# Joining two products of an expert network on TensorE: one pass for the first product of tile q+2 and the second of tile q

**Profiler page.** The page is one execution under the profiler, slowest core; times in us unless marked ns, Lnnn a source line. Parts: engine busy times, 40 slices in busy tenths (PEclk is TensorE's granted clock), DMA queues, the critical chain, the costliest instruction groups (busy, mean ns, idle before and its releaser), DMA issues.

```text
span 615.7 us, 18693 instructions
## 1 busy us (share of the span) xinstructions
PE 557.2 (91%) x6548; PEld 512.1 (83%) x6548; DVE 466.7 (76%) x1001; ACT 410.1 (67%) x966; POOL 287.7 (47%) x326
## 2 busy tenths in 40 slices
PE   6992158999999999999989999599999999999996
PEld 5992047999999999999967777589999999999996
DVE  5778997888887788778749996766676666676664
ACT  3899977676677776676355663177667776766763
POOL 0024075655655554653254141555555555555532
PEclk9999999999999999999999986799999999999999
DMA  7999002211111111111081223111111111211110
GB/s 248 369 371 377 26 26 96 62 46 54 54 46 55 42 46 44 45 54 29 16 275 35 100 71 129 31 37 60 47 53 53 45 54 36 54 46 46 51 29 15
DMA packets 34873, 51.94 MB, mean 84 GB/s; under 512 B 6747, under 2 KB 27933, under 8 KB 34528
## 3 DMA queue, kind: packets, MB, share of 16 engines
q1 hardware_dynamic: 24800, 31.93, 15.3%
q0 software_dynamic: 9984, 18.83, 11.3%
HBM read 37.98 MB, written 14.59 MB: 85 GB/s over the span
## 4 chain that ended last, share of the span: by engine, by line
PE 73%; DVE 11%; issue 6%; DMA 4%; POOL 3%; ACT 1%; SPq 1%; POOLq 0%; DVEq 0%; ACTq 0%
PE banks L1263 30%; PE banks L1285 10%; PE banks L1287 10%; PE banks L1286 10%; PE banks L1196 4%; PE banks L1238 3%; DVE weights_arena L1122 2%; PE banks L1168 2%; POOL weights_arena L424 1%; DVE weights_arena L1103 1%; DMA recf<-records,sorti 1%; DVE weights_arena L1119 1%; DMA weights_arena<-x_after_ffn 1%; DVE weights_arena L1131 1%; DMA x_after_ffn<-weights_arena,sorti 1%
## 5 line engine op out<-in xcount | busy, mean ns | idle before, releaser
L617 ACT ACTIVATE weights_arena<-banks,b1t,inv 128x128 f32<-128x128 f32 (+7 forms) x624 | 220.1, 459 | 31.3 <-PE banks L1263 31.2
L1263 PE MATMUL banks<-weights_arena 128*128 128x128 f16 (+7 forms) x3744 | 206.9, 214 | 1.1 <-DVE weights_arena L948 1.0
L1263 PEld LDWEIGHTS banks<-weights_arena 128*128 x3744 | 200.1, 98 | 3.2 <-issue 2.1
L1285 PE MATMUL banks<-weights_arena 128*128 (+7 forms) x624 | 170.3, 273 | 0.2 <-issue 0.2
L1286 PE MATMUL banks<-weights_arena 128*128 (+7 forms) x624 | 170.1, 273 | 0.0
L1287 PE MATMUL banks<-weights_arena 128*128 (+7 forms) x624 | 170.1, 273 | 0.0
L962 DVE TENSOR_SCALAR weights_arena<-weights_arena,hscale 128x512 f16<-128x512 f32 (+5 forms) x156 | 74.2, 476 | 76.3 <-ACT weights_arena L617 75.6
L965 DVE SCALAR_TENSOR_TENSOR weights_arena<-weights_arena,hscale 128x512 f16<-128x512 f32 (+5 forms) x156 | 109.8, 704 | 5.6
L591 ACT ACTIVATE weights_arena<-banks,xscale 128x256 f16<-128x256 f32 (+7 forms) x78 | 35.6, 456 | 90.9 <-PE banks L1238 90.9
L424 POOL DMA_INDIRECT recf<-records,sorti x78 | 77.1, 989 | 23.8 <-issue 23.8
L430 POOL DMA_INDIRECT out<-weights_arena,sorti x39 | 39.5, 1013 | 78.1 <-DVE weights_arena L982 71.3
(11 more groups left out here) (216 smaller groups left out, 647.1 us busy)
## 6 DMA issues: line engine op xcount, KB each, us to landing
weights_arena<-L_ffn_W SPq DMA_DIRECT2D x16, 1024.0 KB, 12.6
weights_arena<-x_after_ffn SPq DMA_DIRECT2D x8, 516.0 KB, 8.7
weights_arena<-L_attn_u SPq DMA_DIRECT2D x8, 512.0 KB, 11.2
x_after_ssm<-weights_arena SPq DMA_DIRECT2D x8, 512.0 KB, 2.9
weights_arena<-L_ffn_b SPq DMA_DIRECT2D x2, 1024.0 KB, 5.3
recf<-records,sorti POOLq DMA_INDIRECT x78, 2.5
weights_arena<-L_attn_u,sorti POOLq DMA_INDIRECT x39, 3.1
x_after_ffn<-weights_arena,sorti POOLq DMA_INDIRECT x39, 2.5
```

The costliest lines, as they stand in the source:

```text
L617: last = act.activation(hb[q % 2][:, f, 0:width(q)], src, ACT.Gelu, bias=b1t[:, bass.ds(e * FC + f, 1)], scale=inv1[:, bass.ds(e, 1)])
L1263: last = pe.matmul(acc[:, f * P:f * P + n_cols], weights[wpart * DC + d], xts[q % 2][:, xpart, d, 0:n_cols], start=(n == 0), stop=(n == 5))
L1285: pe.matmul(acc, hs[q % 2][:, 0, f, of], high, start=(f == 0), stop=False)
```

**Starting point.**

| | before |
|---|---|
| median of three runs | 612.98 us |
| profiled execution, its own time | 617.47 us |
| its span in the profile | 615.7 us |
| TensorE matmuls busy (PE) | 557.2 us, 91% |
| weight loads busy (PEld) | 512.1 us, 83% |
| VectorE busy (DVE) | 466.7 us, 76% |
| ScalarE busy (ACT) | 410.1 us, 67% |
| GpSimd busy (POOL) | 287.7 us, 47% |
| share of TensorE in the chain that ended last | 73% |
| granted clock, mean | 0.98; 1.00 from 140 to 290 us and from 440 to 560 us |
| low part of x, L948, mean of one | 457 ns |
| high part of h, L962, mean of one | 476 ns |

**Reference program.**

```python
def _L0_ffn_ref(hidden_states, Wr, W1, b1, W2, b2):
    x = hidden_states.reshape(b * s, d)
    router_probs = jax.nn.softmax(x @ Wr, axis=-1)
    expert_idx = jnp.argmax(router_probs, axis=-1)
    p_max = jnp.max(router_probs, axis=-1, keepdims=True)
    def expert_mlp(w1, bb1, w2, bb2):              # 256 -> 1024 -> 256
        h = jax.nn.gelu(x @ w1 + bb1, approximate=False)
        return h @ w2 + bb2
    ...
    return (p_max * next_states).reshape(b, s, d)

x = x + 0.5 * _L0_ffn_ref(_layernorm(x), ...)
x = x + _L0_attn_ref(_layernorm(x), ...)           # a state-space scan
x = x + 0.5 * _L0_ffn_ref(_layernorm(x), ...)
```

**Change tried.** TensorE works two first products alone at the entry of a stage. Then each pass holds the first product of tile q+2 and the second product of tile q, as two matmuls of the first and one of the second in turn, in two halves; the turn of tile q+3 stands between the halves. The second product of a tile is now two steps behind its first. ScalarE's gelu and VectorE's split are queued by halves, so that half 0 of one tile and half 1 of the tile before it share a pass, and the low part of x of tile q+3 and the result of tile q-1 move with them. At the end of a stage two second products run alone. The number of matmuls and their sizes stay. The unused column variant is removed. Of the diff, that removal and the removed old functions, which are shown above, are left out.

```diff
+                def gelu(q, half):
+
+                    e = experts[q]
+                    act.wait_ge(s["m1"], q * 2 + half + 1)
+                    if q >= 2:
+                        act.wait_ge(s["hsplit"], q * 2 - 3 + half)
+                    for f in range(half * 4, half * 4 + 4):
+                        src = bank[2 * (q % 2) + half][:, (f % 4) * P:(f % 4) * P + width(q)]
+                        last = act.activation(hb[q % 2][:, f, 0:width(q)], src, ACT.Gelu,
+                                              bias=b1t[:, bass.ds(e * FC + f, 1)], scale=inv1[:, bass.ds(e, 1)])
+                    last.then_inc(s["gelu"], 1)
...
+                gelu(0, 0)
+                gelu(0, 1)
+                high_x(2)
+                gelu(1, 0)
                 for q in range(NT):
-                    e = experts[q]
-                    for half in range(2):
-                        act.wait_ge(s["m1"], q * 2 + half + 1)
-                        if half == 0 and q >= 2:
-                            act.wait_ge(s["hsplit"], q * 2 - 2)
-                        for f in range(half * 4, half * 4 + 4):
-                            src = bank[2 * (q % 2) + half][:, (f % 4) * P:(f % 4) * P + width(q)]
-                            last = act.activation(hb[q % 2][:, f, 0:width(q)], src, ACT.Gelu,
-                                                  bias=b1t[:, bass.ds(e * FC + f, 1)], scale=inv1[:, bass.ds(e, 1)])
-                        last.then_inc(s["gelu"], 1)
-                    if by_columns(q - 1):
-                        copy_columns(q - 1)
-                    if q + 2 < NT:
-                        high_x(q + 2)
+                    if q + 1 < NT:
+                        gelu(q + 1, 1)
                     if q + 3 < NT:
                         norm(q + 3)
+                        high_x(q + 3)
+                    if q + 2 < NT:
+                        gelu(q + 2, 0)
...
+                def split_h(q, half):
 
                     sc = hscale[:, bass.ds(experts[q], 1)]
+                    if half == 0 and q >= 2:
                         dve.wait_ge(s["m2"], q - 1)
+                    f = slice(4 * half, 4 * half + 4)
+                    dve.wait_ge(s["gelu"], q * 2 + half + 1)
 ...
...
                 split_x(0)
                 if ph == 1:
                     low_part(5, 1)
-                    low_part(6, 1)
                 split_x(1)
                 if ph == 1:
+                    low_part(6, 1)
                     low_part(7, 1)
-                split_h(0)
+                split_x(2)
+                split_h(0, 0)
+                split_h(0, 1)
                 for q in range(NT):
-                    if q + 2 < NT:
-                        split_x(q + 2)
-                    if by_columns(q - 1):
+                    if q + 1 < NT:
+                        split_h(q + 1, 0)
+                    if q >= 1:
                         result(q - 1)
                     if q + 1 < NT:
-                        split_h(q + 1)
+                        split_h(q + 1, 1)
                     if q + 3 < NT:
                         expert_of(q + 3)
-                    if not by_columns(q):
-                        result(q)
+                        split_x(q + 3)
                     if ph == 1:
                         if 4 <= q < 16 and q % 2 == 0:
                             double(1 << (q // 2 - 2))
+                result(NT - 1)
...
+                PARTS = ((0, 0, 0), (0, 0, 1), (0, 1, 0), (0, 1, 1), (1, 0, 0), (1, 1, 0))
+
+                def products(first_of, second_of, meanwhile=None):
+
+                    if first_of is not None:
+                        pe.wait_ge(s["xt"], first_of + 1)
+                        w1, n_cols, x = weight_at[first_of], width(first_of), xts[first_of % 2]
+                    if second_of is not None:
+                        if second_of >= 2:
+                            pe.wait_ge(s["o_chain"], second_of - 1)
+                        if second_of == 0 and ph == 1:
+                            pe.wait_ge(w_lo, NW)
+                        w2, rows, h = weight_at[second_of], slice(0, width(second_of)), hs[second_of % 2]
+                        out_of = bank[4 + second_of % 2][rows, 0:D]
                     for half in range(2):
+                        fs = range(4 * half, 4 * half + 4)
+                        w1_of, w2_of = {}, {}
+                        if first_of is not None:
+                            acc = bank[2 * (first_of % 2) + half]
+                            if first_of >= 2:
+                                pe.wait_ge(s["gelu"], first_of * 2 - 3 + half)
+                            for f in fs:
+                                for wpart in range(2):
+                                    for d in range(DC):
+                                        w1_of[f, wpart, d] = big[:, bass.ds(w1 + 2 * (wpart * WE + d * F + f * P), 2 * P)] \
+                                            .bitcast(F16)
+                            for a in w1_of.values():
+                                pe.lower_ap(a, for_matmul_weights=True)
+                        if second_of is not None:
+                            pe.wait_ge(s["hsplit"], second_of * 2 + half + 1)
+                            for f in fs:
+                                for k in range(2):
+                                    w2_of[f, k] = big[:, bass.ds(w2 + (WB + (2 * f + k) * 2 * D), 2 * D)].bitcast(F16)
+                            for a in w2_of.values():
+                                pe.lower_ap(a)
+
+                        def first(f, k):
+
+                            if first_of is None:
+                                return
+                            wpart, d, xpart = PARTS[k]
+                            last = pe.matmul(acc[:, f % 4 * P:f % 4 * P + n_cols], w1_of[f, wpart, d], x[:, xpart, d, 0:n_cols],
+                                             start=(k == 0), stop=(k == 5))
+                            if k == 5 and f == fs[-1]:
+                                last.then_inc(s["m1"], 1)
+
+                        def second(f, k):
+
+                            if second_of is None:
+                                return
+                            hpart, wpart = ((0, 0), (0, 1), (1, 0))[k]
+                            last = pe.matmul(out_of, h[:, hpart, f, rows], w2_of[f, wpart], start=(f == 0 and k == 0),
+                                             stop=(f == FC - 1 and k == 2))
+                            if f == FC - 1 and k == 2:
+                                last.then_inc(s["m2"], 1)
+
+                        for f in fs:
+                            for k in range(3):
+                                first(f, 2 * k)
+                                first(f, 2 * k + 1)
+                                second(f, k)
                         if half == 0 and meanwhile is not None:
                             turn_tile(meanwhile)
...
+                weight_at = {}
                 turn_tile(0)
                 idle(8 if ph == 1 else 5, bank[3])
                 pe.wait_ge(owners, ph)
-                w = weights_of(0)
+                for q in range(2):
+                    weight_at[q] = weights_of(q)
                 if ph == 1:
                     pe.wait_ge(w_lo, FIRST_LOW)
-                product1(0, w, meanwhile=1)
+                products(0, None, meanwhile=1)
+                products(1, None, meanwhile=2)
                 for q in range(NT):
-                    if q + 1 < NT:
-                        w_next = weights_of(q + 1)
                     if q + 2 < NT:
-                        turn_tile(q + 2)
-                    if q + 1 < NT:
-                        product1(q + 1, w_next)
-                    if by_columns(q - 1):
-                        turn_back(q - 1)
-                    if by_columns(q):
-                        product2_columns(q, w)
-                    else:
-                        product2(q, w)
-                    w = w_next
+                        weight_at[q + 2] = weights_of(q + 2)
+                    products(q + 2 if q + 2 < NT else None, q, meanwhile=q + 3 if q + 3 < NT else None)
+                    del weight_at[q]
```

More of the change, by code:

```diff
@@ L61 @@
 BETWEEN = (NJ + 2, NT - 1)
-COLUMNS = (NJ + 3, NJ + 3)
 class Chain:
@@ L181, in macaron @@
         xts = [view(10240 + k * 256, 2, DC, P, dt=F16) for k in range(2)]
-        outcols = [view(6912 + k * D, DC, P) for k in range(2)]
         xs = view(0, NJ, RW)
@@ L227, in macaron @@
         a_nb = sem("a_nb")
-        cols_done = sem("cols_done")
-        cols_out = sem("cols_out")
         a_t = sem("a_t")
@@ L272, in width @@
             return P if slot(q) < NJ else STEP * (NT - slot(q))
[L274 to L280, removed]
         def in_slot(k):
@@ L949, in split_x @@
                         .then_inc(s["xt"], 1)
-                def split_h(q):
+                def split_h(q, half):
                     sc = hscale[:, bass.ds(experts[q], 1)]
```

(27 more changed lines are left out.)

**Estimate beforehand.** TensorE was taken to bound both expert stages; 613.0 us plus 2.4 for the stage entries and 1.5 for late issue gave about 616.9 us. The prediction was 616.5 us, 80% range 610.5 to 627.

**After the run.** New time over old: 1.0897, so slower.

The changed kernel takes 668.89 us (median of nine runs, 667.43 to 673.28), the kernel before 614.58 us in the runs beside it: a ratio of 1.0897, 95% interval 1.0868 to 1.0926, or 54.3 us more. The profiled execution took 671.05 us; its span is 669.3 us.

The account below looks back on a forecast made before the run.

Parts of the forecast that it names:

- the two smaller terms: Added to the kernel before's 613.0 us: 2.4 us for the stage entries and 1.5 us for late instruction issue.
- mixing them gives a steady tile almost nothing: Steady tile: matmuls of 128 and 256 columns take 0.056 and 0.109 us, look column-bound, so alternating them gains almost nothing.
- The issue term: Start of each half, 24 weight addresses behind the expert's number load: 15 us if fully exposed, a tenth taken, 1.5 us.
- The entry: Stage start: TensorE, ready after 5.5 us, waits for splits until 6.7 us; 1.2 us, twice, 2.4 us.
- ScalarE's chain: Within a pass, half a gelu, normalising, turn, high x, half a gelu: some 4.7 us, below TensorE's 5.5.
- the change keeps every matmul and its width: Both expert stages: matmuls and widths stay, and no TensorE wait is removed, as a steady tile has none; no cost added.

**Why the prediction was wrong.**

The prediction said 616.5 us (610.5 to 627), 0.6% over the kernel before. It is 668.9 us, 9% over. The side was right, but only by the two smaller terms, a dearer entry of each stage and late issue of instructions; the size was not, because the largest cause had no term. Of the 54.3 us, 27.9 went when the narrow tiles loaded full stationary operands, 9.7 more when the expert's number was read earlier, and 16.7 remained.

**The main cause was missing from the sum.** The prediction said that no matmul changes its width, that short and long matmuls are bound by their columns, and that mixing them gives a steady tile almost nothing. For full tiles that held: three matmuls in turn take 0.222 us, and one after the other they took 0.221 us. It did not ask which stationary operands become neighbours. In a tile of 64, 48 or 32 tokens the second product loads only that many columns of h. Before, its 24 matmuls stood together, and the stationary width changed twice in a tile. Now each stands between matmuls of a first product with 128 columns: 48 changes a tile at about 0.11 us. The group of three takes 0.44 us in these passes (64 tokens; 0.437 at 48 and 0.430 at 32) and not 0.222, so by this estimate 24 x (0.22 + 0.215 + 0.208) = 15.4 us a stage, 31 us in both. With 128 columns loaded for these tiles, and all else as changed, the kernel took 641.0 us, 27.9 us less than 668.9: half of the 54.3 us, and the main cause. And with narrow and full stationary operands alternated in the kernel before, which has no joint pass, the time rose from 614.7 to 625.9 us. It is the change of width that costs, not the narrow operand (24 in a row run at 0.11 us) and not the joint pass.

The Trainium skill states in "TensorEngine Tiling (Array Packing)", Tiling Modes, that changing the tiling mode drains TensorE (Key Properties), and lists 128x64 and 128x32 beside 128x128 as modes (Available Configurations). If an operand of at most 64 columns is run in such a mode by its size alone, the rule fits where the cost falls here: 0.21 to 0.23 us between starts instead of 0.11 at 64, 48 and 32 columns, and nothing extra at 80. At 112 columns a group takes 0.19 us beside pairs of 16 moving columns, where 128 columns beside pairs of 32 take 0.16, so at most 0.03 us more. No run shows the mode itself.

The profile of the kernel before already showed the price. The first of the 24 matmuls of the 64-token tile lasts 0.30 us where the others last 0.27, its successor starts 0.14 us later and not 0.11, the turn behind the last one starts after 0.20, and the tile takes 5.73 us from turn to turn instead of 5.51. Who looks only at a tile of full width does not see it. The prediction looked at one steady tile and took it for all 39.

**The issue term had the right place and the wrong size.** The prediction said that the sequencer's lead is thin where a pass begins with the load of the expert's number and a burst of 24 addresses, priced the full exposure at 0.2 us in each of 76 passes, 15 us (74 passes have that load), and took a tenth, 1.5 us. In most full tiles each head of a pass misses 0.08 to 0.19 us. With the number read ahead of the turn in the middle of the pass, on top of the full stationary operands, the time fell from 641.0 to 631.3 us: 9.7 us, more than six times the term. In the kernel before, the turn's weight loads came late by issue seven times in one stretch, with the turn still there to cover the rest; the change takes that cover away, and a tenth had no row to support it. The burst of 24 addresses stayed where it was in that run, and its steady full tiles turned every 5.52 us, so there it cost nothing.

**The entry was named rightly and priced somewhat low.** It was to cost 1.2 us in each stage, the first joint pass starting 6.7 us after the first matmul. It started after 10.0 and 8.1 us, and TensorE waits there for the split of h for 3.3 and 1.6 us. With the work made equal (first matmul of the stage to a later turn, 23.4 us before and 25.4 us now in stage one; 8.8 and 10.8 us in stage two), each entry costs 2.0 us, 4 us in all, late heads included. In stage one ScalarE works 2.0 us on the high part of the last weights (from 90.9 us) ahead of the first gelu (93.3), and after TensorE's wait the granted clock averages 0.57 over 4 us. That part is read from the traces and was not tried.

**ScalarE's chain** within a pass was put at 4.7 us against 5.5 and off the path. With the number read early the full tiles turn every 5.52 us, so this held for them.

**What stays open.** With full stationary operands and the number read early the kernel took 631.3 us, 16.7 us over the kernel before; in the profiles its stages are 8.3 and 7.0 us longer. Of these the entries are 2.0 and 4.0 us (25.5 us against 23.4 in stage one, 12.7 against 8.8 in stage two; in both some 3 us of matmuls ran at the lower clock level). In the narrow tiles' first products, whose matmuls are short, instructions come late: the timeline of TensorE in that kernel, around the middle of the pass of an 80-token first product and around its end:

```profile
191.94 0.44 PE L1224 MATMUL banks<-ident,weights_arena 128*128 128x128 f32 x2
192.55 0.24 PE L1273 MATMUL banks<-weights_arena 128*128 128x80 f16 x2 [0.17 <-issue]
...
194.62 0.27 PE L1283 MATMUL banks<-weights_arena 128*128 x1
195.16 0.28 PE L1273 MATMUL banks<-weights_arena 128*128 128x128 f16 x2 [0.26 <-issue]
```

From the turn to the pair it is 0.61 us where a full tile has 0.22, in four tiles of each stage; from the long matmul to the next head it is 0.54 us here and 0.46 to 0.79 at five other heads of stage one, where 0.11 is normal. That is an estimated 1.6 us in each stage and 3 us more in stage one. Five tiles around one of 48 tokens take 27.7 us in stage one where they took 26.5. Whether the burst of addresses makes these instructions late, and how the rest divides, stays open.

The step that failed, then, is "the change keeps every matmul and its width": true of each matmul, and not enough, as the price of a matmul depends on the stationary width of the one before it. The sum had no term for the narrow tiles; the runs put it at 27.9 us.

**What to carry to other kernels.**

Before two streams of matmuls are interleaved, list the stationary shapes of both, the odd tiles' too: going between 128 columns and 64 or fewer costs about 0.11 us each way here, so either keep equal widths together or load the full 128 columns, which cost nothing here, where each matmul has 256 moving columns. And note what stood behind each register load in the old order: the turn that covered it was worth 9.7 us over 74 passes, about 0.13 us in each.

**What the runs showed that was not expected.**

- A change of the stationary width costs the same in both directions (0.21 us full to narrow, 0.22 narrow to full, against 0.11 to 0.12) and almost the same for 64, 48 and 32 columns (groups of 0.44, 0.437 and 0.430 us).
- Loading 128 columns where 64, 48 or 32 were needed made the joint kernel 27.9 us faster; the wider loads cost no time that shows, as the group of three stayed at 0.22 us.
- The granted clock averaged 0.57 over 4 us after a wait of 3.3 us in the changed kernel's first stage, and did not fall after one of 1.6 us in its second. With full stationary operands for the narrow tiles it did not fall in the second stage either, after a wait of 2.04 us. With the expert's number read early as well it did, after a wait of 1.93 us, as the windows there show: the average is 0.57 over 4 us, and a group of three took 0.43 us in place of 0.22 for some 3 us. So the length of the last wait alone does not tell which it will be:

```profile
413.00:417.00 4.00, 2.07 (x35) 1.86 (x33) 2.81 (x5) 4.00 (x12) 2.61 (x3) 1.00 0.26 66
417.00:421.00 4.00, 4.00 (x33) 3.52 (x32) 2.54 (x5) 0.26 (x1) 0.00 (x0) 0.57 0.03 6
```
